# Four graph layers on one core: the second layer's read-back stage skewed by one block

## The edit

Iteration b now holds work of two blocks: TensorE does y of block b-1, the sums of block b, then the products of block b-1; VectorE the outer products of b-1, the one-hots of b, then the update of b-1; ScalarE follows TensorE's order. The first block's sums stand before the loop, the last block's y, products and update behind it. GpSimd waits for VectorE's last outer product of the block in place of the copied sums. TensorE and VectorE load two registers of the block table in place of three.

```diff
--- before.py
+++ after.py
@@ -333,10 +333,10 @@
         def table_reg(eng, row, b, hi):
             return eng.value_load(tab[0:1, row, ds(b, 1)], min_val=0, max_val=hi)
 
-        def source_regs(eng, b):
+        def source_regs(eng, b, first=False):
 
             return [eng.value_load(tab_s[0:1, row, ds(b, 1)], min_val=lo, max_val=hi)
-                    for row, lo, hi in ((0, 1, T), (1, 0, 2 * T), (2, 0, T * P))]
+                    for row, lo, hi in ((0, 1, T), (1, 0, 2 * T), (2, 0, T * P))[:3 if first else 2]]
 
         def bounded(v, hi):
             return nc.s_assert_within(v, 0, hi, skip_runtime_bounds_check_because=
@@ -485,7 +485,7 @@
                 if l == 1:
                     barrier(sp, "sp")
                     with sp.Fori(0, NB) as b:
-                        n, base, start = source_regs(sp, b)
+                        n, base, start = source_regs(sp, b, True)
                         with sp.Fori(0, n) as i:
                             g = base + i
                             for a in range(2):
@@ -605,7 +605,7 @@
 
                         pool.wait_ge(z["zT_ps"], b * NG + NG)
                         held()
-                        pool.wait_ge(z["ax"], b + 2)
+                        pool.wait_ge(z["z_s"], b * 4 + 4)
                         held()
                         for i in range(3):
                             xv = x_all[:, ds(b, 1), S + V * i:S + V * i + V].rearrange("p o u -> p (o u)")
@@ -795,7 +795,8 @@
                     nc.scalar.activation(small[:, 8:10, :], small[:, 6:8, :], ACT.Sin).then_inc(r["func_out"], 1)
                 if l == 1:
                     z = bsem
-                    with act.Fori(0, NB) as b:
+                    def taken(b):
+
                         act.wait_ge(z["axT_ps"], b + 1)
                         act.sem_inc(go, 1)
                         nc.scalar.activation(xs[:, 1:2, 0:S], x_all[:, ds(b, 1), 0:S], ACT.Copy)
@@ -803,9 +804,15 @@
                         nc.scalar.activation(xs[:, 0, 0:S], banks[0][:, 256:256 + S], ACT.Copy)
                         nc.scalar.activation(conv_all[:, ds(b, 1), 0:D], banks[0][:, 256:256 + D].unsqueeze(1), ACT.Copy)\
                             .then_inc(z["ax"], 1)
+
+                    def turned(b):
+
                         act.wait_ge(z["axT_ps"], b + 2)
                         act.wait_ge(z["y_ps"], b + 1)
                         nc.scalar.activation(xsT[0:S, 0, :], banks[0][0:S, 0:2 * P], ACT.Copy).then_inc(z["axT"], 1)
+
+                    def products(b):
+
                         for q in range(NG):
                             n = b * NG + q
                             act.wait_ge(z["zT_ps"], n + 1 + NG)
@@ -815,6 +822,14 @@
                         act.wait_ge(z["z_mm"], b * NG + NG + 2)
                         act.wait_ge(z["out"], b + 1)
                         nc.scalar.activation(acc_sb, banks[3][:, 0:P], ACT.Copy).then_inc(z["acc"], 1)
+
+                    taken(0)
+                    with act.Fori(1, NB) as b:
+                        turned(b - 1)
+                        taken(b)
+                        products(b - 1)
+                    turned(NB - 1)
+                    products(NB - 1)
                     barrier(act, "act")
                 act.wait_ge(r["func_in"], l + 1 + (l >= 2))
                 nc.scalar.activation(small[:, 12, :], small[:, 11, :], ACT.Sqrt).then_inc(r["func_out"], 1)
@@ -1039,9 +1054,9 @@
                             last = tr(banks[1 + q % 2][:, P * c:P * c + P], src[:, c0:c0 + P], ident[:, :])
                         last.then_inc(z["zT_ps"], 1)
 
-                    with pe.Fori(0, NB) as b:
-                        n, base, _ = source_regs(pe, b)
-                        pe.wait_ge(z["axT"], b + 1)
+                    def read(b):
+
+                        n, base = source_regs(pe, b)
                         mm(banks[0][:, 256:256 + D], zeros_bf[:, 0:P], zeros_bf[:, 0:D], start=True, stop=False)
                         with pe.Fori(0, n) as i:
                             g = base + i
@@ -1054,6 +1069,9 @@
                                 last.then_inc(q1["mm_done"][a], 1)
                         mm(banks[0][:, 256:256 + D], zeros_bf[:, 0:P], zeros_bf[:, 0:D], start=False, stop=True)\
                             .then_inc(z["agg_ps"], 1)
+
+                    def halves(b):
+
                         pe.wait_ge(z["ax"], b + 2)
                         for h in range(2):
                             last = tr(banks[0][:, P * h:P * h + P], xs[:, h, 0:P], ident[:, :])
@@ -1080,6 +1101,14 @@
                             last.then_inc(z["z_mm"], 1)
                         pe.wait_ge(z["acc"], b + 1)
                         mm(banks[3][:, P:P + S], acc_sb, two_eye[:, :], start=True, stop=True).then_inc(z["out"], 1)
+
+                    read(0)
+                    with pe.Fori(1, NB) as b:
+                        halves(b - 1)
+                        read(b)
+                        products(b - 1)
+                    halves(NB - 1)
+                    products(NB - 1)
                     barrier(pe, "pe")
                 if l < LAYERS - 1:
                     publish(l + 1)
@@ -1284,12 +1313,11 @@
 
                 z = bsem
                 q1 = sems[1]
-                with dve.Fori(0, NB) as b:
-                    def cols(t, c0, n):
-                        return t[:, ds(b, 1), c0:c0 + n].rearrange("p o c -> p (o c)")
-
-                    n, base, _ = source_regs(dve, b)
-                    dve.wait_ge(z["ax"], b + 1)
+                def cols(t, b, c0, n):
+                    return t[:, ds(b, 1), c0:c0 + n].rearrange("p o c -> p (o c)")
+
+                def read(b):
+                    n, base = source_regs(dve, b)
                     v.tensor_scalar(node_id[:, :], iota[:, :], blk128[:, ds(b, 1)], None, ALU.add).then_inc(z["nid"], 1)
                     dve.wait_ge(z["nid"], b + 1)
                     dve.sem_inc(go, 1)
@@ -1303,21 +1331,25 @@
                                             .broadcast_to([P, BT, P]),
                                             node_id[:, :].unsqueeze(1).broadcast_to([P, BT, P]), ALU.is_equal)\
                                 .then_inc(q1["hot_ready"][a], 1)
+
+                def outer(b):
                     dve.wait_ge(z["ax"], b + 2)
                     for p in range(4):
 
                         dve.wait_ge(z["zT_ps"], b * NG + 2 * p + 2)
                         v.tensor_tensor(zs[:, p, :].rearrange("p (u v) -> p u v", v=S),
-                                        cols(x_all, 16 * p, 16).unsqueeze(2).broadcast_to([P, 16, S]),
-                                        cols(conv_all, 0, S).unsqueeze(1).broadcast_to([P, 16, S]), ALU.mult)\
+                                        cols(x_all, b, 16 * p, 16).unsqueeze(2).broadcast_to([P, 16, S]),
+                                        cols(conv_all, b, 0, S).unsqueeze(1).broadcast_to([P, 16, S]), ALU.mult)\
                             .then_inc(z["z_s"], 1)
+
+                def update(b):
                     dve.wait_ge(z["y_ps"], b + 2)
                     for i in range(3):
                         for h, by in enumerate((conv_all, x_all)):
                             last = v.tensor_tensor(
                                 tt.rearrange("p (w h r) -> p h w r", h=2, r=V)[:, h, :, :],
                                 ps[:, 2048 + 1024 * h:3072 + 1024 * h].rearrange("p (w r) -> p w r", r=V),
-                                cols(by, S + V * i, V).unsqueeze(1).broadcast_to([P, V, V]), ALU.mult)
+                                cols(by, b, S + V * i, V).unsqueeze(1).broadcast_to([P, V, V]), ALU.mult)
                         last.then_inc(z["y_used"] if i == 2 else bil_own, 1)
 
                         if i == 2:
@@ -1329,17 +1361,25 @@
                             .then_inc(bil_own, 1)
                         dve.wait_ge(bil_own, b * 7 + (5 if i == 2 else 2 * i + 2))
 
-                    v.scalar_tensor_tensor(upd[:, 0, :], cols(x_all, 0, D), 2.0, cols(self_all, 0, D), ALU.mult,
+                    v.scalar_tensor_tensor(upd[:, 0, :], cols(x_all, b, 0, D), 2.0, cols(self_all, b, 0, D), ALU.mult,
                                            ALU.add).then_inc(bil_own, 1)
                     dve.wait_ge(bil_own, b * 7 + 6)
 
                     dve.wait_ge(z["out"], b + 2)
-                    v.tensor_tensor(cols(x_all, S, 3 * V), upd[:, 0, S:D], upd[:, 1, S:D], ALU.add)\
+                    v.tensor_tensor(cols(x_all, b, S, 3 * V), upd[:, 0, S:D], upd[:, 1, S:D], ALU.add)\
                         .then_inc(bil_own, 1)
-                    v.tensor_tensor(cols(x_all, 0, S), upd[:, 0, 0:S], banks[3][:, P:P + S], ALU.add)\
+                    v.tensor_tensor(cols(x_all, b, 0, S), upd[:, 0, 0:S], banks[3][:, P:P + S], ALU.add)\
                         .then_inc(z["done"], 1)
                     dve.wait_ge(z["done"], b + 2)
```

(8 more changed lines are left out.)

## The computation

```python
agg = jax.ops.segment_sum(msg, row, num_segments=n)
a0 = agg[:, :64]
a1 = agg[:, 64:].reshape(n, 32, 3)
xs = node_features[:, :64]
xv = node_features[:, 64:].reshape(n, 32, 3)
u0 = jnp.einsum('nu,nv,uvw->nw', xs, a0, Wu_ss) * INV64 + jnp.einsum('nui,nvi,uvw->nw', xv, a1, Wu_vv) * (INV_SQRT3 * INV32)
u1 = jnp.einsum('nu,nvi,uvw->nwi', xs, a1, Wu_sv) * INV_SQRT2048 + jnp.einsum('nui,nv,uvw->nwi', xv, a0, Wu_vs) * INV_SQRT2048
u0 = u0 + xs @ Lu_s * INV8
u1 = u1 + jnp.einsum('nui,uw->nwi', xv, Lu_v) * INV_SQRT32
...
return node_features + upd
```

## Where the time went without the edit

| what | value |
|---|---|
| time, median of 3 runs | 5814.2 us (5809.68 to 5814.25) |
| the profiled execution's own time | 5816.03 us |
| its span | 5814.3 us |
| read-back stage | about 2340 to 3600 us of the span |
| one block in it (conv_all copied at 3008.02, the next at 3058.57) | 50.5 us |
| busy in 2900 to 3050 us, of 150: TensorE, VectorE, ScalarE, GpSimd | 110.37, 101.50, 21.93, 41.55 us |
| granted TensorE clock in that stretch (1 is full speed) | 0.81 |

### One profiled run, no edit

The page is one execution under the profiler, slowest core; times in us unless marked ns, Lnnn a source line. Parts: engine busy times, 40 slices in busy tenths (PEclk is TensorE's granted clock), DMA queues, the critical chain, the costliest instruction groups (busy, mean ns, idle before and its releaser), DMA issues.

```text
span 5814.3 us, 111276 instructions
## 1 busy us (share of the span) xinstructions
PE 4399.4 (76%) x22963; PEld 2659.7 (46%) x22964; DVE 3041.0 (52%) x7542; ACT 1669.6 (29%) x5267; POOL 3470.6 (60%) x3399
## 2 busy tenths in 40 slices
PE   3788888876666665777777777787888768888887
PEld 2444444445545544455554554333333334545454
DVE  5566665643333333666666666444444444444444
ACT  1333333332222222111111112333333313444443
POOL 0777777717777777222222221677777727777776
PEclk7888988887787777788888787889888969999999
DMA  2232222222222222222222221222222212222222
GB/s 73 71 72 71 72 71 71 72 90 79 80 79 79 80 80 75 77 68 68 61 63 61 66 68 35 64 69 69 69 69 70 69 37 70 70 70 70 70 70 72
DMA packets 317013, 405.64 MB, mean 70 GB/s; under 512 B 124600, under 2 KB 227752, under 8 KB 316856
## 3 DMA queue, kind: packets, MB, share of 16 engines
q0 software_dynamic: 156288, 267.35, 17.4%
q1 hardware_dynamic: 155158, 135.00, 8.7%
q10 hardware_dynamic: 5538, 3.00, 0.2%
HBM read 319.26 MB, written 85.77 MB: 70 GB/s over the span
## 4 chain that ended last, share of the span: by engine, by line
issue 18%; POOL 16%; DVE 11%; DMA 7%; PE 5%; DVEq 2%; SPq 1%; POOLq 1%; ACT 0%; ACTq 0%
POOL gathered L582 16%; DMA gathered<-msgs 4%; DVE ebuf L1310 4%; DMA idx_slot<-in_src_t 3%; DVE upd L1327 3%; PE ps L1051 3%; DVE agg_in L1317 2%; PE ps L880 1%; DVEq L338 1%; DVE attr L1301 1%; PE ps L881 0%; PE ps L934 0%; SPq L435 0%; PE ps L902 0%; SPq L499 0%
## 5 line engine op out<-in xcount | busy, mean ns | idle before, releaser
L582 POOL DMA_INDIRECT gathered<-table,idx_slot x2448 | 2333.4, 953 | 1060.9 <-issue 1050.2
L771 ACT ACTIVATE ebuf<-ps,mask_k 128x96 f32<-128x96 f32 (+1 forms) x3030 | 752.8, 340 | 1050.7 <-PE ps L927 1030.7
L564 POOL DMA_INDIRECT msgs<-gathered,idx_slot x808 | 788.0, 975 | 359.3 <-issue 174.6
L934 PE MATMUL ps<-ebuf 128*128 128x448 f32 (+1 forms) x1512 | 806.1, 617 | 198.2 <-DVE ebuf L1441 84.7
L1465 DVE TENSOR_TENSOR ebuf<-ps,gathered 128x256 f32<-128x256 f32 x606 | 257.1, 424 | 1149.1 <-POOLq L580 1054.8
L916 PE MATMUL ps<-w,hidT 64*128 64x192 f32 (+1 forms) x4872 | 731.3, 365 | 4.4 <-ACT hidT L697 4.4
L613 POOL TENSOR_TENSOR aggT<-x_all,conv_all 128x1024 f32 x75 | 190.2, 2560 | 887.7 <-ACT conv_all L804 887.7
L916 PEld LDWEIGHTS ps<-w,hidT 64*128 64x128 f32 (+1 forms) x4872 | 543.3, 199 | 347.1 <-issue 272.5
L927 PE MATMUL ps<-ebuf 128*32 128x320 f32 x4848 | 464.3, 456 | 253.8 <-DVE ebuf L1475 253.6
L1470 DVE TENSOR_TENSOR ebuf<-ps,gathered 128x384 f32<-128x384 f32 x1212 | 613.1, 547 | 0.0
L908 PE MATMUL ps<-attr,w 128*128 128x256 f32 (+1 forms) x1224 | 529.3, 516 | 39.8 <-DMA attr<-in_a8T 16.4
(11 more groups left out here) (303 smaller groups left out, 5220.0 us busy)
## 6 DMA issues: line engine op xcount, KB each, us to landing
gathered<-msgs SPq DMA_DIRECT2D x244, 322.0 KB, 3.1
gathered<-table,idx_slot POOLq DMA_INDIRECT x2448
ebuf<-table SPq DMA_DIRECT2D x202, 75.0 KB, 1.9
msgs<-gathered,idx_slot POOLq DMA_INDIRECT x808, 2.4
table<-ebuf SPq DMA_DIRECT2D x25, 400.0 KB, 2.3
attr<-in_a16T SPq DMA_DIRECT2D x408, 16.0 KB
attr<-in_a8T SPq DMA_DIRECT2D x408, 8.0 KB
table<-row_out SPq DMA_DIRECT2D x75, 80.0 KB, 1.6
```

Of the source, the lines that this page charges most:

```text
L564: pool.indirect_dma_start(msgs[:, :], bass.IndirectOffsetOnAxis(ap=idx_slot[:, s0:s0 + 1], axis=0), gathered[:, h, j, :], None).then_inc(q ...
L582: pool.indirect_dma_start(gathered[:, h, j, 0:D], None, table[l][:, :], bass.IndirectOffsetOnAxis(ap=idx_slot[:, h * BT + j:h * BT + j + 1 ...
L771: last = nc.scalar.activation(stage[:, a, c1:c1 + V * m].rearrange("p (m c) -> p m c", c=V), win_chunks[:, c0:c0 + step * (m - 1) + 1:step ...
L934: mm(ps_node[:, 0:wagg], s2[:, a, :], stage[:, a, 0:wagg], start=False, stop=False)\
```

## Timing with the edit

New time over old: 0.9629, so faster.

| what | before | after |
|---|---|---|
| time, median of 4 runs each, side by side | 5814.23 us | 5600.27 us (5594.48 to 5603.67) |
| ratio | 1 | 0.9629, 95% interval 0.9613 to 0.9646 |
| the profiled execution: own time, span | 5816.03, 5814.3 us | 5594.48, 5592.7 us |
| one block of the stage, the one shown | 50.5 us | 41.0 us |
| mean distance between the outer products of two blocks, all 25 blocks | 49.8 us | 40.7 us |

The account below looks back on a forecast made before the run. The prediction took VectorE to set the stage's period of 50.5 us a block; 5.8 us saved a block, about 145 us over 25 blocks, plus some 15 us, gave 5655 us, range 5595 to 5735.

Parts of the forecast that it names:

- The outer products: VectorE's four outer products a block: with GpSimd waiting for the last, 11.94 us become about 5.5, 6.4 saved.
- The wait of 2.44 us for the copied sums: VectorE's wait after a block's last one-hot: filled by the update of the block before, 2.4 us saved.
- The clash moved to the one-hot builds: GpSimd now runs beside the next block's one-hot builds on VectorE: charged 1.5 us a block.
- the strongest way to the other side: Disturbance moves whole to ten one-hot builds (8 us), output wait 2.3 us: about 5850 us; chance of slower 0.07.
- The wait of VectorE's update for TensorE's output: Output 15.2 us after y's end, wanted about 14.8 us after the update begins: costs perhaps 1.5 us.
- The rest: One register load less and a busier TensorE (granted clock 0.81) may add some 15 us of gain.
- The sum: Net saving a block on VectorE: 6.4 + 2.4 - 1.5 - 1.5 = 5.8 us, over 25 blocks about 145.

## Looking back

### Why the prediction was right, and which terms were off

The kernel went from 5814 to 5600 us; the prediction said 5655 us, range 5595 to 5735. It said rightly that VectorE's row of work sets the pace of a block (128 nodes) and which waits and slow instructions leave that row; but the gain was 214 us and not 160, and the time lies 5 us above the lower end of the range. That row is: building the one-hots of a block (the builds), the outer products of its scalars, and the update, which multiplies TensorE's result y with the vectors and adds TensorE's output.

**The main cause is that GpSimd's vector products no longer run beside VectorE's outer products (7.3 us less in the block shown, 2.3 of them lost again at the builds), together with an order in which VectorE goes on with another block's work instead of waiting for copied sums and register loads (4.5 us less).** Each half was run alone: GpSimd's later wait in the old order took 5718 us, the new order with GpSimd's old wait 5698 us, both together 5600 us; the kernel before took 5820 us beside these runs, so the halves are worth 101 and 121 us and the whole 219.

*The outer products (said: 11.94 us become about 5.5 because two engines disturb each other).* Right. With only GpSimd's wait moved they took 4.63 us. The estimate came from comparing nanoseconds per element of two instructions with the same operand pattern, one beside GpSimd and one not; it was 0.9 us too high: 512 elements took 692 ns and 1024 undisturbed ones 1220, so part of the 692 doesn't double. Which instructions are slowed shows in the trace before: VectorE's multiplications of y, with one operand in PSUM, took 1.21 us beside GpSimd (at 3020.59) and 1.22 us without it (at 3025.39). The Trainium skill says this on the page "SBUF — State Buffer", section "Who interferes with whom": a VectorE instruction with two inputs in SBUF contends with a GpSimd instruction that reads SBUF, and one with at most one input there, outside the two-port modes, does not. The trace agrees on both sides: beside GpSimd 1.21 us with an operand in PSUM, 3.04 us with both in SBUF.

*The wait of 2.44 us for the copied sums.* Right: it is gone, because the update of the block before fills it.

*The clash moved to the one-hot builds (said: 1.5 us).* Right in kind, too small. The stretch from the first to the last build went from 17.2 to 19.5 us, and with GpSimd's products cut almost to nothing the kernel took 68 us less, 2.7 us a block. The builds went from 0.69 to 1.48 us on average: in the block shown the five that run beside GpSimd take 1.7 to 2.8 us, the other five 0.7. Builds also wait for rows and for TensorE in both kernels, so ten that lose 0.8 us each on average cost the block 2.3 us and not the 8 that the prediction named as the strongest way to the other side.

*The wait of VectorE's update for TensorE's output (said: 1.5 us).* Wrong: none. The prediction took over the 15.2 us from y to the output of the old order. In the old order TensorE's granted clock in the first 5.7 us of that stretch was 0.50, which is 1.2 GHz; in the new order, where the stretch follows on the sums, it was 1.00 throughout, and the stretch took 13.1 us (2919.65 to 2932.71). The first 32 multiplications took 5.97 us in the old order and 3.79 in the new, which is the whole difference. The output came 0.2 us before VectorE wanted it (2932.71 against 2932.91); 2.2 us later, an estimate from these numbers, would have been a wait of 2.0 us. The two windows, first of the kernel before and then of the kernel after (columns PE, PEld, DVE, ACT, POOL busy, PEclk, DMA share, GB/s):

```profile
3016.30:3022.00 5.70, 5.70 (x32) 4.36 (x32) 5.70 (x4) 1.79 (x3) 5.35 (x2) 0.50 0.00 0
```

```profile
2919.60:2932.70 13.10, 12.22 (x125) 8.65 (x122) 12.59 (x9) 6.56 (x13) 0.00 (x0) 1.00 0.31 93
```

A duration of TensorE taken from one order is one at the clock it had there. The lower level did not go away altogether. Before, it stood in two places of a block: from the second half of y into the products (0.50 in 3013 to 3022 us), and over the start of the sums. After, one is left, from y (0.50 in 2934.2 to 2940.7 us) into the sums. At the start of the sums, before and then after (there 24 multiplications took 6.5 us):

```profile
3040.00:3045.00 5.00, 4.49 (x17) 4.50 (x18) 1.59 (x3) 0.00 (x0) 0.00 (x0) 0.50 0.11 13
```

```profile
2941.90:2948.40 6.50, 6.49 (x24) 5.86 (x24) 5.32 (x3) 0.00 (x0) 6.32 (x3) 0.55 0.24 57
```

*The rest (said: some 15 us from one register load less and a busier TensorE).* This is the term that was most underrated. The register loads and other steps between the update and the first build fell from 3.38 to 1.27 us a block, 2.1 us or about 50 us in all, because the loads now run under the outer products. One load fewer has nothing to do with it: with the third load put back the kernel took 5597 us. TensorE's clock did rise, from 0.81 to 0.85 in a stretch of 150 us, and on VectorE's row that is seen at the output above.

*The sum.* Said: 6.4 + 2.4 - 1.5 - 1.5 = 5.8 us a block. Read from the traces: 7.3 + 2.4 + 2.1 - 2.3 = 9.5 us in the block shown, 9.1 us as the mean distance of the blocks (49.8 to 40.7 us). Of the 3.7 us between 5.8 and 9.5, the outer products make 0.9, the output 1.5 and the register loads and steps 2.1 (0.6 of it foreseen as the 15 us), and the clash at the builds takes 0.8 back. Three of the four errors point the same way, so that the range still held is in part luck.

*What each half gave.* With GpSimd's wait alone VectorE had its 7.3 us but stood 3.2 us for y, which it has to multiply right after the outer products; 4.1 us a block were left. With the skew alone the waits and the steps between blocks went (4.5 us), but GpSimd still ran beside the outer products, which fell only to 9.51 us, and an addition of the update rose from 0.26 to 1.85 us; a block took 45.0 us. Moving GpSimd's wait in the new order then gave 4.0 us more (45.0 to 41.0): the outer products lost 4.9 us and the update 1.8, while the builds, beside which GpSimd now runs, took 2.6 more (16.9 to 19.5); and y is long done when the update wants it, because the builds stand between. So the moved wait was worth about 4 us a block in either order, each time for other reasons; neither half needs the other for its gain, and neither is the whole.

### What to carry to other kernels

When an elementwise instruction takes more than twice the time per element of a like one in the same trace, look at what GpSimd does meanwhile and at how many operands lie in SBUF; moving GpSimd's start can be worth nearly as much as reordering the work (here 101 us alone, against 121). Put the other engine's work where the disturbed instructions wait for something else anyway, and check that the engine freed doesn't run into the next wait (here 3.2 of 7.3 us). Don't carry a duration of TensorE over to another order without the clock that it had (here 15.2 against 13.1 us). A software skew also hides register loads and loop steps if long instructions of the same engine are issued ahead of them (here 4.63 us over up to three loads of 0.7 us).

### What the runs showed of the hardware that was not expected

- A small VectorE instruction can lose far more than its own length: the addition of 96 elements, 0.26 us alone, took 1.85 us when one of GpSimd's products (1.91 us alone) ran beside it.
- The two engines come close to taking turns. In the kernel before, an outer product of VectorE ends 1.08 us after a product of GpSimd has ended, and the next of GpSimd's ends 1.77 us after that: a pair every 2.85 us in the block shown. Alone, VectorE's follow each other every 1.14 us and GpSimd's every 1.87 us, together 3.01. The Trainium skill, on the page "SBUF — State Buffer", section "Terms", says that the loser blocks fully, for the whole instruction of the other; the trace agrees but for these 0.16 us a pair, and no run here shows where they come from.
- The disturbance goes both ways: GpSimd's products took 1.91 us each while VectorE waited or worked with operands in PSUM (GpSimd's wait alone moved). Beside the outer products the first, which begins 0.05 us ahead of VectorE's, takes 1.91 us and the two others 2.89; beside the builds the mean is 2.20 us.
- Not all of TensorE's work lengthens at the lower clock. Four multiplications of y took 3.68 us at a clock of 1.00 (2913.38 us, with GpSimd's wait alone moved) and 3.68 us where it was 0.50 from their second on (2933.64 us, the whole change). The starts of such weight loads are 0.86 us apart at either level.
